# One softmax block pair summed by an accumulating transfer, and the first product in parts of 6, 5 and 2

**Trace summary.** One profiled execution on the slowest core, in us unless ns is written; L12 is line 12 of the kernel. 1 busy time (PEld: TensorE's weight loads), 2 busy tenths in 40 slices (PEclk: granted clock), 3 DMA queues, 4 the chain that ended last, 5 costly groups with the idle time before them and its releaser, 6 DMA issues.

```text
span 2750.1 us, 89749 instructions
## 1 busy us (share of the span) xinstructions
PE 2602.5 (95%) x40636; PEld 1988.3 (72%) x40636; DVE 1997.4 (73%) x1698; ACT 1834.5 (67%) x2144; POOL 1905.0 (69%) x984
## 2 busy tenths in 40 slices
PE   1599999999999999999999999999999999999978
PEld 1477777777777777777777777777777777777755
DVE  0387877777778787778778787867777778787752
ACT  0377777676767777677666777767776777777752
POOL 6878878666668777676767878767676666767620
PEclk9799999999999999999999999999999999999998
DMA  1021233223223333322323333223232323323242
GB/s 36 2 70 48 70 85 93 82 85 96 85 85 91 94 90 88 91 81 82 96 84 87 90 87 97 83 81 94 81 97 81 91 81 96 91 82 110 86 136 88
DMA packets 136298, 231.94 MB, mean 84 GB/s; under 512 B 16636, under 2 KB 103484, under 8 KB 135917
## 3 DMA queue, kind: packets, MB, share of 16 engines
q1 hardware_dynamic: 130796, 223.56, 27.6%
q0 software_dynamic: 5120, 2.63, 0.7%
HBM read 213.02 MB, written 13.11 MB: 82 GB/s over the span
## 4 chain that ended last, share of the span: by engine, by line
PE 74%; DVE 7%; DMA 7%; ACT 6%; issue 3%; POOL 3%; ACTq 0%; POOLq 0%
PE wide L697 18%; PE bank_r L681 17%; PE bank_r L708 13%; PE bank_q L721 11%; PE wide L672 6%; DVE e L427 4%; ACT e L523 4%; DMA inv_bc<-inverse 3%; PE bank_z L758 3%; DMA inverse<-inv 3%; PE bank_q L729 2%; PE bank_q L738 2%; DVE inv L473 2%; POOL rows L325 1%; ACT bank_i L530 1%
## 5 line engine op out<-in xcount | busy, mean ns | idle before, releaser
L427 DVE TENSOR_TENSOR e<-e,bank_i 128x2000 f32<-128x2000 f32 x512 | 1145.5, 2237 | 530.6 <-ACT bank_i L530 530.6
L523 ACT ACTIVATE e<-wide 128x1600 f32<-128x1600 f32 x640 | 964.1, 1506 | 304.1 <-PE wide L697 300.9
L697 PE MATMUL wide<-xr,diag 32*128 32x200 f32 x10240 | 616.7, 355 | 34.3 <-ACT e L523 18.3
L681 PE MATMUL bank_r<-cw,x0t 128*128 128x200 f32 x3328 | 634.5, 342 | 3.3 <-ACT x0t L552 3.3
L681 PEld LDWEIGHTS bank_r<-cw,x0t 128*128 128x128 f32 x3328 | 556.0, 191 | 64.2 <-issue 60.3
L697 PEld LDWEIGHTS wide<-xr,diag 32*128 32x128 f32 x10240 | 421.9, 185 | 220.9 <-issue 111.8
L708 PE MATMUL bank_r<-e,consts 128*32 128x200 f32 x10240 | 511.2, 336 | 5.0 <-ACT res L574 4.1
L530 ACT COPY bank_i<-inv_bc 128x400 f32<-128x400 f32 x512 | 254.6, 497 | 320.7 <-DMA inv_bc<-inverse 176.7
L339 POOL TENSOR_TENSOR diag<-wd,consts 128x1280 f32<-128x1280 f32 x128 | 307.0, 2399 | 230.5 <-PE wide L697 230.2
L376 POOL TENSOR_TENSOR x_pad<-x_pad,ways 128x1600 f32<-128x1600 f32 x128 | 462.1, 3610 | 1.5 <-DVE x_pad L481 1.5
L721 PE MATMUL bank_q<-e,vsel 128*32 128x200 f32 x8192 | 449.8, 337 | 2.3 <-ACT stage L584 2.3
(11 more groups left out here) (78 smaller groups left out, 1793.6 us busy)
## 6 DMA issues: line engine op xcount, KB each, us to landing
inv_bc<-inverse SPq DMA_DIRECT2D x512, 200.0 KB, 3.2
cw<-in_cw SPq DMA_DIRECT2D x303, 312.5 KB
inverse<-inv SPq DMA_DIRECT2D x128, 100.0 KB
rows<-in_tbl,ids_sb POOLq DMA_INDIRECT x160
e<-in_cw SPq DMA_DIRECT2D x6, 312.5 KB
x_pad<-in_cw SPq DMA_DIRECT2D x4, 312.5 KB
cw<-in_cw SPq DMA_DIRECT2D x1, 1200.0 KB
cw<-in_w SPq DMA_DIRECT2D x1, 800.0 KB
```

Of the source, the lines that this page charges most:

```text
L427: dve.tensor_tensor(part, part, inv_ps.unsqueeze(1).to_broadcast([P, NI, 2 * G1]), ALU.mult).then_inc(norm1_ready, 1)
L523: act.activation(e1[n % 2][:, :, i, :], wide[:, :, 0:2 * G1], ACT.Exp).then_inc(exp1_ready, 1)
L681: last = pe.matmul(res_ps, x0t[:, c, :], cw0[:, c, :], start=c == 0, stop=c == TCHUNKS - 1)
L697: last = pe.matmul(wide[:, b, h * G1:(h + 1) * G1], diag[at_b, h, i, :, :].rearrange("p k f -> p (k f)"), xr[n % 2][at_b, h, :], start=Tru ...
```

**Starting point.**

| what | value |
|---|---|
| time, median of 3 | 2751.04 us (2747.81 to 2753.95) |
| the profiled execution | 2751.9 us, span 2750.1 us |
| PE busy | 2602.5 us (95%) |
| PE weight loads busy | 1988.3 us (72%) |
| DVE busy | 1997.4 us (73%) |
| POOL busy | 1905.0 us (69%) |
| ACT busy | 1834.5 us (67%) |
| granted PE clock, mean | 0.986 |
| DMA queues | q1 27.6%, q0 0.7% of 16 engines |
| share of PE in the chain that ended last | 74% |
| DVE, DMA, ACT, POOL in that chain | 7%, 7%, 6%, 3% |

**Reference program.**

```python
for wq, wk, wv, cw in params:            # two layers, 200 outputs each
    x0_wk = inputs * wk                  # inputs: (512, 40, 32)
    x0_wv = inputs * wv
    xi_wq = res * wq                     # res: (512, 40, 32), then (512, 200, 32)
    phi = jnp.einsum('bfk,bgk->bkfg', x0_wk, xi_wq)
    alpha = jax.nn.softmax(phi, axis=2)  # over the 40 fields f
    x = alpha * jnp.transpose(x0_wv, (0, 2, 1))[:, :, :, None]
    x = x.reshape(Bb, Kk, -1)
    out = jnp.einsum('bkc,cj->bjk', x, cw[0])
    outs.append(out)
    res = out
z = jnp.concatenate(outs, axis=1).sum(axis=-1)
h = jnp.concatenate([z, dense_ctx], axis=1)
h = jnp.maximum(h @ W_top1 + b_top1, 0.0)
h = jnp.maximum(h @ W_top2 + b_top2, 0.0)
y = h @ W_top3
```

**Change tried.** After the first block's exponential SP copies that block of `e1` (128 x 1600 fp32) to a new tile `e1_two`. After the second block's, POOL issues a transfer that adds that block to `e1_two`. PE sums `e1_two` in place of the two blocks, as the last group of the step, and the other three blocks as before. `res0` is done in parts of 6, 5 and 2 of its 13 chunks rather than 6 and 7, ACT copies its result one exponential later, and `best0_neg` shares the memory of `z_acc`, with waits for that.

```diff
@@ sync
+            def copy_first(n):
+                sp.wait_ge(exp1_ready, NI * n + 1)
+                need(sp, sum1_done, n)
+                sp.dma_start(e1_two[:, :, :], e1[n % 2][:, :, 0, :]).then_inc(two_in, 16)
...
+            copy_first(0)
             for n in range(1, TILES + 1):
                 spread_inverse(n - 1)
+                if tile(n):
+                    copy_first(n)
@@ gpsimd, between args0 of tile n+4 and the last product of x0 of tile n+3
+                if tile(n):
+                    pool.wait_ge(exp1_ready, NI * n + 2)
+                    pool.wait_ge(two_in, 16 * (n + 1))
+                    pool.dma_start(e1_two[:, :, :], e1[n % 2][:, :, 1, :], accum_op=ALU.add).then_inc(two_ready, 16)
@@ vector: best0_neg
-                o = octet_at(n, 6)
+                o = octet_at(n, 5)
                 if o is not None:
                     w = ways[o % 2]
+                    need(dve, z_folded, (n - 2) // OCT + 1)
@@ scalar: the copy of res moves from after exp1(n, 1) to after exp1(n, 2)
             def copy_z(k):
+                act.wait_ge(best_ready, min(k + 1, OCTS))
@@ tensor
             def sums(m, i):
-                pe.wait_ge(exp1_ready, NI * m + i + 1)
-                if i == 0:
+                if i == 1:
+                    pe.wait_ge(two_ready, 16 * (m + 1))
+                else:
+                    pe.wait_ge(exp1_ready, NI * m + i + 1)
+                if i == 2:
                     pe.wait_ge(res_copied, min(m + 3, TILES))
                 for h in range(2):
                     for b in range(GROUPS):
-                        last = pe.matmul(sum_ps[b * K:(b + 1) * K, :], sel_w[:, h, :],
-                                         e1[m % 2][:, b, i, h * G1:(h + 1) * G1],
-                                         start=i == 0 and h == 0, stop=i == NI - 1 and h == 1)
-                if i == NI - 1:
+                        part = e1_two[:, b, :] if i == 1 else e1[m % 2][:, b, i, :]
+                        last = pe.matmul(sum_ps[b * K:(b + 1) * K, :], sel_w[:, h, :], part[:, h * G1:(h + 1) * G1],
+                                         start=i == 2 and h == 0, stop=i == 1 and h == 1)
+                if i == 1:
                     last.then_inc(sum1_done, 1)
@@ tensor, step(n)
                     args1(n, 0)
                 if tile(n + 2):
-                    res0(n + 2, 0, TCHUNKS // 2)
+                    res0(n + 2, 0, 6)
                 if here:
                     args1(n, 1)
                 if tile(n + 2):
-                    res0(n + 2, TCHUNKS // 2, TCHUNKS)
+                    res0(n + 2, 6, 11)
...
                     args1(n, 2)
-                    sums(n, 0)
+                if tile(n + 2):
+                    res0(n + 2, 11, TCHUNKS)
...
                     args1(n, 3)
-                    sums(n, 1)
+                    sums(n, 2)
...
                 if here:
-                    sums(n, 2)
                     sums(n, 3)
                     sums(n, 4)
+                    sums(n, 1)
                 z1_at(3)
```

More of the change, by code:

```diff
@@ L107, in build @@
         best0 = [sb(f"best0_{i}", [P, OCT, F]) for i in range(2)]
-        best0_neg = sb("best0_neg", [P, OCT, F])
         ends = sb("ends", [P, 2, OCT])
@@ L123, in build @@
         inv_bc = sb("inv_bc", [P, GROUPS, 2 * G1])
+        e1_two = sb("e1_two", [P, GROUPS, 2 * G1])
         vsel = sb("vsel", [P, GROUPS, 2 * NI, K])
@@ L127, in build @@
         z_acc = sb("z_acc", [P, 2, G1])
+        best0_neg = z_acc[:, :, :].rearrange("p r g -> p (r g)")[:, 0:OCT * F].rearrange("p (t f) -> p t f", f=F)
         zt = sb("zt", [HG + DENSE, 4, B])
@@ L210, in build @@
         exp1_ready = sem("exp1_ready")
+        two_in = sem("two_in")
+        two_ready = sem("two_ready")
         sum1_done = sem("sum1_done")
@@ L569, in step @@
                     spread(n - 1, 1)
[L570 to L574, removed]
                 if done:
@@ L589, in step @@
                     exp1(n, 2)
+                if tile(n + 2):
+                    m = n + 2
+                    act.wait_ge(res_done, m + 1)
+                    need(act, z0_done, (m - RING + OCT // 2) // OCT + 1 if m >= RING else 0)
+                    act.copy(res[:, m % RING, :], res_ps).then_inc(res_copied, 1)
                 if prev:
```

**Forecast.** The prediction took PE to bound the second layer: 2751 us less 87 for the removed sums, plus 32 for stalls on the addition and 10 for gain given up, made 2706, rounded to 2705 us, range 2655 to 2800.

**After the run.** New time over old: 1.1535, so slower.

| | before | after |
|---|---|---|
| time, median | 2751.89 us (4 runs) | 3170.84 us (4 runs, 3166.12 to 3184.26) |
| ratio of after to before | | 1.1535, 95% interval 1.1514 to 1.1556 |
| PE busy | 2602.5 us (95%) | 2709.5 us (86%) |
| PE matmul instructions | 40636 | 38588 |
| POOL busy | 1905.0 us (69%) | 2093.3 us (66%) |

The change made the kernel 419 us slower. PE has one group of sums fewer in each tile, 2048 instructions in all, and yet is busy 107 us longer.

What follows compares the result with a forecast made beforehand.

Steps and rivals of the forecast that it cites:

- the landing of the addition: POOL's adding transfer, issued by about 1414 us, takes 5 to 7 us and lands at 1419 to 1421.
- the price of the wait: PE's likely stall for the addition, 0 to 1 us per tile; 0.25 us on average costs 32 us.
- strongest way to slower: Accumulating transfer takes 8 to 9 us, PE stalls 1.7 us a tile, 218 us, ending near 2880; slower overall 0.32.
- The price of the removed group: In PE's second-layer sums, one group fewer in each of 128 tiles at 0.68 us saves 87 us.
- the tail behind the fifth exponential: PE's sums at the end of the step, claimed to keep three groups, the removed one coming out earlier.
- the 2664 us of the sum: Whole-kernel time if nothing else binds: 2751 us less 87 us of PE work.
- a slack of 1.1 us: Gap between DVE's last multiplication and the reciprocal, shrinking to 0.4 us; some tiles lose gain, 10 us or so.
- GpSimd doesn't bind alone: POOL loses under 3 us a tile and had idle time before the diagonals, so it doesn't bind alone.

**Why the prediction was wrong.**

It forecast 2705 us within 2655 to 2800; the kernel took 3171.

**The main cause: TensorE waits, in 116 of 128 tiles, for the adding transfer, which lands too late.** With the same transfers running, but TensorE not waiting for them in the step, the kernel took 2870.6 us: 300 of the 435 us that lie between the changed kernel and the same kernel without transfers (2735.9 us). Most of that is the adding: with GpSimd's transfer made a plain copy of the same size, and the wait kept, the kernel took 2873.0 us. These two numbers are two ways to remove much of the same loss, not two losses. In the run with the plain copy the transfer landed about 1.9 us earlier, and GpSimd's instructions behind it were not slowed either; what each of the two is worth wasn't measured alone. The plain copy is not free: it is still 137 us above the kernel without transfers.

**The step that failed: the landing of the addition, and with it the price of the wait.** The prediction placed SyncE's copy right after the fourth broadcast of the inverse and let it take 5 us, which held: 5.2 us at the median. It had GpSimd issue the addition at about 1414 us of its tile and estimated 5 to 7 us for it: landing at 1419 to 1421 against a need at 1419.7, a wait of 0.25 us a tile, 32 us in all. The addition took 8.5 us at the median, up to 14.3. Put into the same timetable, 8.5 us is a landing at 1422.5, 2.8 us late in each tile, or some 358 us. The trace shows 301.5 us of TensorE waiting, 2.4 us a tile. The prediction's strongest way to slower had the addition at 8 to 9 us, but with 1.7 us of stall a tile, where its own timetable gives 2.3 to 3.3; so it ended at 2880 us, and not at some 2960 to 3090.

**The deadline was part of a loop.** Nothing makes up for a late addition later, because the next copy is itself tied to the sums. In one kind of tile SyncE issues the copy only after it has sent the inverse of the tile before, and that inverse needs the sums that wait for the addition: one group of sums 0.9, reciprocal 1.4, inverse out 2.6, broadcasts issued 3.6, copy 6.4, issue 0.5, addition 8.3, together 23.85 us. In another kind the copy waits for the tile's first exponential, which follows TensorE's own work behind the sums; such a tile took 23.09 us. In 33 tiles the addition waited for the second exponential and not for the copy. The chain that ended last holds the addition in 115 of 128 tiles, and the mean tile went from 20.16 to 23.51 us.

The Trainium skill ("DMA: Bandwidth & Descriptors", Anatomy of one DMA) fits a transfer issued by GpSimd by 2.0 us and bytes over 436 GB/s; for 819,200 bytes that is 3.9 us, an estimate. Here GpSimd's plain transfer took about 6.6 us and its adding one 8.5 us, and the measurement decides.

**What the wait does to the clock was left out.** After a stall of 5.09 us TensorE ran at a granted clock of 0.50, and the turn of x0 took 2.97 us and not 1.57. The turns of x0, which come right behind the wait, took 287.9 us in all, against 215.7 before. Over the execution TensorE was busy 2709.5 us for 38588 matmuls at a mean clock of 0.938, and 2597.8 us for the same count at 0.970 where it didn't wait for the addition. How much of the 419 us the lower clock alone makes wasn't measured: it counts only in the tiles where TensorE's work is in the loop.

**The price of the removed group was nearly right, its place was not.** The prediction had 87 us from 0.68 us a tile. Without the transfers, five groups against four measured 79.8 us. But it said that the tail behind the fifth exponential keeps its three groups, as if the order in it didn't matter. The kernel with four groups and no transfers took 2735.9 us, 14 us under before. That kernel has two groups behind the fifth exponential, block 4's and block 1's, where the kernel before has one. With the same four groups, and only block 4's behind that exponential, it took 2699.6 us. So the new order took 36 us of the gain; another 36 us, down to the 2664 us of the sum, weren't taken apart, though the chain there runs through VectorE in some tiles. The prediction had allowed 10 us for that, from a slack of 1.1 us that it read between a multiplication and the reciprocal; VectorE had other work in between in that tile and was idle for 0.34 us only. In the changed kernel that order isn't free to choose: the pair is last because its addition lands late.

**GpSimd doesn't bind alone: half right.** The prediction gave it under 3 us a tile and let it pass. Its own added work is that small: a mean of 1.35 us a tile for the issue and 1.4 us for the slower instructions behind it. But the issue also holds it. Ahead of its products it waited 443 us for the copy and the second exponential in the run where TensorE didn't wait for the result, and TensorE waited 70.9 us for the diagonals. With the issue moved behind the products these 70.9 us became 13.0, and the time fell from 2870.6 to 2800.9 us.

**What stays open.** The last 65 us, from 2735.9 us without transfers to 2800.9 us with transfers that TensorE doesn't wait for and that hardly hold a product up, could be contention for DMA, the issue of the two transfers, or GpSimd's slower instructions; no run takes them apart. One trace speaks for contention: SyncE waited 308.5 us for the inverse's way to DRAM with the transfers and 265.1 us without, 43 us more, and that way lies in the loop through VectorE. Nor was the shared memory of `best0_neg`, or the parts 6, 5 and 2, tried alone.

**What to carry to other kernels.**

Before moving work from a busy engine to a transfer, write down the closed loop that the transfer joins, from one tile's result to the same result of the next, and add up its durations: here the loop had 23 to 24 us in it for a mean tile of 20.2. An adding transfer is not a copy with an extra operation: it took 8.5 us where copies of the same size took 5.2 and 6.6. And if a forecast rests on a slack near nothing, take each end of the estimate through the same timetable: 8.5 us in place of 5 to 7 made the addition 2.8 us late a tile by that timetable, and 2.4 us of waiting were measured. And where a group of work is placed in an engine's program behind one that waits, it is paid for in the loop of that wait: moving one group ahead of that wait was worth 36 us here, of the 87 that the removed group had promised.

**What the runs showed of the hardware.**

- For the same 800 KB between the same tiles, SyncE's copy landed in 5.2 us, GpSimd's in 6.6 us (in the chain of the run with the plain transfer), and GpSimd's adding one in 8.5 us. GpSimd's plain transfer is 192 packets; its adding one and SyncE's plain one are 528 each. A packet of 1600 bytes took 166 ns in the adding transfers and 82 ns in SyncE's queue (its copies and the broadcasts of the inverse).
- GpSimd's issue took 0.79 us for the plain transfer and 1.31 us for the adding one, at the median. The product that follows it went from 3.61 us to 4.16 us behind the adding transfer, and was 3.63 us behind the plain one. It is not the only one: the next product, 128x200, went from 0.61 to 1.15 us (0.62 behind the plain one), and the diagonals from 2.40 to 2.66 us (2.40). With the adding issue moved behind both products they took 3.60 and 0.61 us. So GpSimd's instructions are slower for a while behind an issue that adds, and no run shows which part of the adding does it. After the change (duration ns min/median/max):

```profile
L387 POOL DMA_DIRECT2D e_two<-e x128: 1287/1306/1444, 123.8 to 3104.1; - x128
L391 POOL TENSOR_TENSOR x_pad<-x_pad,ways x128: 3564/4158/4236, 81.9 to 3027.6; 128x1600 f32<-128x1600 f32 x128
```

and with the plain transfer:

```profile
L387 POOL DMA_DIRECT2D e_two<-e x128: 789/792/834, 123.5 to 2805.2; - x128
L391 POOL TENSOR_TENSOR x_pad<-x_pad,ways x128: 3563/3634/3659, 81.7 to 2736.0; 128x1600 f32<-128x1600 f32 x128
```

- VectorE's instruction that writes `best0_neg` (128x320, once in eight tiles) took 1.49 us at the median before and 3.70 us after the change, 3.12 us with the plain transfer, and about 0.6 us in the kernels without transfers or with the addition issued late. It moved to another step in all of them, and no run shows what slows it.
